# A state-space scan whose drives are built another way: turned and scaled u in the first chunk, GpSimd in the state buffer in the second

## The chip, the cores and the metric

The kernel runs on the 8 cores of one Trainium2 chip as one program. Each pair of cores has one of the four batch rows; each core returns 256 of its 512 tokens. The time is in microseconds of device time of the slowest core. Before the change it was 214.32 us (median of 3 runs, 213.87 to 215.16).

The engines are named as the profile names them: PE (TensorE, matmuls and transposes), DVE (VectorE), ACT (ScalarE), POOL (GpSimd), SP (which only issues DMAs here). SBUF is the state buffer, PSUM holds the results of PE in 8 banks of 512 float32 per partition.

## The reference, cut to what matters

The program is one decoder layer: layer norm and a Mamba block with a residual, then self attention and cross attention, then a mixture of 8 experts. The change lies in the Mamba block's recurrence:

```python
dt = softplus(x_dbl[:, :64] @ W_dt + b_dt)          # [b, l, 256]
A = -exp(A_log)                                      # [256, 16]
def step(h, inp):
    dt_t, B_t, C_t, x_t = inp
    dA  = exp(dt_t[..., None] * A)                   # decay
    dBx = dt_t[..., None] * B_t[:, None, :] * x_t[..., None]   # drive
    h   = dA * h + dBx
    return h, sum(h * C_t[:, None, :], axis=-1)
y = (ys + xc * Dp) * silu(z);  out = y @ W_out
```

With u = dt * x, the drive of state n is u times row n of B. Channels (256) are partitions in two tiles (d), time runs along the free axis, and the 16 states are taken in 8 pairs.

## The kernel before, in words

**Tiling.** Time is two chunks c of 256 tokens (two tiles t of 128). `order` lists 16 steps (c, p): chunk 0 with pairs p = 0..7, then chunk 1. One step handles 128 partitions x 1024 elements (2 channel tiles, 2 states, 256 times).

**One step, by engine.** ACT computes the decays into `dA` (four exponentials, L633; first column zero, which cuts the scan between states). The drives come from PE: ACT and POOL each write two of four diagonal matrices with B on the diagonal (`diag`, L649 and L502, a ring of 3), and `drive` (L1193) multiplies the turned u (`uT`, time on partitions) by them, in a ring of two PSUM bank pairs. DVE runs `scan` (L868), one instruction over 128x1024 from `dA` and PSUM into `hs`. PE spreads row n of C over all partitions (`spread_c`, L1210), and DVE multiplies `hs` by it (`weigh`, L885, from `hs` and PSUM into `wy`, a ring of 3). The sum over states is shared by PE (`sum_states`, an identity matmul into PSUM bank 5, L1223) and POOL (`add_states`, L520, into `ysum`), which PE adds at the end of a chunk (L1230).

**Between the chunks.** POOL multiplies the last state of chunk 0 by the first decay of chunk 1 (`carry_state`, L525), and PE adds this `carried` column to the drive of chunk 1 in PSUM by an extra small matmul for each channel tile (L1198).

**Order.** Each engine has one in-order queue, written out by hand; semaphores with counted steps join them. DVE's queue is: scan of the next step, then weigh of this one; between them stand `steps_dt(1)` (softplus sum and u of chunk 1, L849, L852, L860) after the scan of step (0, 1), then `gate_y(0)`, `residual1(0)` and `attn_xn(0)` in chunk 1. After the last weigh: an add of its two halves (L972), then `gate_y(1)` (L894), the output projection, the norm and the attention projections. POOL's queue also has `late_constants`, fills that attention needs later, spread over the steps. `keep_busy` issues matmuls on zeros (L1103) whose result nobody reads.

## Time and profile before

| quantity | value |
|---|---|
| median of 3 runs | 214.32 us |
| the profiled execution itself | 213.58 us |
| its span on the slowest core | 211.5 us (cores 209.0 to 211.5) |
| busy: PE, DVE, ACT, POOL | 189.7, 129.5, 113.2, 50.8 us |
| scans L868, weighs L885 | 36.5 us in 16, 19.1 us in 16 |

The profile shows one core, the slowest. Between the first instruction and the last lie 211.5 us, and about 2.1 us of the execution's own time lie outside them. Busy time says how long instructions stood on an engine; the idle time before an instruction names the engine that released it. The program has three parts in time: the front (to about 25 us), the scan stage (25 to 90 us) and attention with the experts (90 us to the end).

### The profile page before, as it was taken

The page shows a single profiled execution, that of the slowest core. Times are in us where ns is not written, and L with a number is a line of the kernel's source. Part 1 is how long each engine was busy: PE and PEld are TensorE (multiplying, and loading weights), DVE is VectorE, ACT ScalarE, POOL GpSimd, SP SyncE. Part 2 cuts the span into 40 slices and gives each one's busy share as a digit, 9 for nine tenths or more (in the row PEclk, how much of TensorE's full clock was granted, in tenths as well). Part 3 has the DMA queues.
Part 4 walks back from the last instruction along what each step waited for, and adds up shares of the span by engine and source line. Part 5 has one row for each costly group of instructions (what it writes and reads, how often), then busy time and mean ns, then how long its engine had stood idle before and what let it go on. Part 6 is the DMA issues. An engine that isn't in the chain of part 4 may idle for free.

```text
span 211.5 us, 3449 instructions; the slowest of 8 cores (209.0 to 211.5 us)
## 1 busy us (share of the span) xinstructions
PE 189.7 (90%) x1250; PEld 123.9 (59%) x1250; DVE 129.5 (61%) x240; ACT 113.2 (54%) x249; POOL 50.8 (24%) x93
## 2 busy tenths in 40 slices
PE   7899957997699997897998999988899889999994
PEld 2545745655576875445664555534344455799994
DVE  2786798999958999964678974111693235211112
ACT  3579996396636441005785757832435731635350
POOL 6002414999993662700400000000000000000000
PEclk9999996999979999999999999999999999999999
DMA  4730000000004990145200000000000000000000
GB/s 86 185 138 0 3 3 0 0 2 0 0 3 163 291 335 7 32 56 51 55 19 1 1 4 1 3 0 0 3 2 2 3 0 3 0 0 0 3 2 25
DMA packets 5561, 7.84 MB, mean 37 GB/s; under 512 B 2255, under 2 KB 5161, under 8 KB 5161
## 3 DMA queue, kind: packets, MB, share of 16 engines
q1 hardware_dynamic: 5545, 7.63, 14.3%
q8 instruction: 10, 0.16, 0.3%
q14 instruction: 6, 0.05, 0.1%
HBM read 6.36 MB, written 0.13 MB: 31 GB/s over the span
## 4 chain that ended last, share of the span: by engine, by line
PE 58%; DVE 22%; POOL 6%; ACT 6%; issue 5%; DMA 1%; DVEq 0%; POOLq 0%; ACTq 0%
PE ps L1193 7%; PE ps L1564 7%; PE ps L1557 7%; DVE hs L868 6%; PE ps L1103 5%; DVE wy L885 3%; DVE negm L996 3%; PE ps L1339 3%; PE ps L1408 3%; PE ps L1223 3%; POOL ysum L520 2%; PE ps L1394 2%; PE ps L1365 2%; PE ps L1416 2%; DMA x_tok<-in_x 1%
## 5 line engine op out<-in xcount | busy, mean ns | idle before, releaser
L1193 PE MATMUL ps<-diag,uT 128*128 128x256 f32 x128 | 37.6, 423 | 2.9 <-POOL diag L502 2.9
L868 DVE TENSOR_TENSOR_SCAN hs<-dA,ps 128x1024 f32<-128x1024 f32 x16 | 36.5, 2283 | 5.6 <-PE ps L1193 5.4
L633 ACT ACTIVATE dA<-dts,a_neg 128x255 f32<-128x255 f32 x64 | 27.1, 494 | 10.0 <-DVE hs L868 10.0
L1103 PE MATMUL ps<-busy 128*128 128x512 bf16 x97 | 27.2, 405 | 1.2 <-DVE dA L816 1.2
L1193 PEld LDWEIGHTS ps<-diag,uT 128*128 128x128 f32 x128 | 23.6, 204 | 7.3 <-POOL diag L502 3.8
L520 POOL TENSOR_TENSOR ysum<-ysum,wy 128x512 f32<-128x512 f32 x16 | 20.4, 1272 | 9.7 <-DVE wy L885 8.8
L996 DVE TENSOR_REDUCE negm<-ps 128x1 f32<-128x384 f32 (+1 forms) x32 | 18.6, 619 | 4.1 <-PE ps L1366 3.9
L798 ACT ACTIVATE wy<-ps,cols 128x256 f32<-128x256 f32 x32 | 13.1, 469 | 13.0 <-PE ps L1564 11.3
L885 DVE TENSOR_TENSOR wy<-hs,ps 128x1024 f32<-128x1024 f32 x16 | 19.1, 1197 | 0.0
L756 ACT ACTIVATE hs<-ps 128x896 f32<-128x896 f32 x16 | 14.6, 915 | 7.1 <-PE ps L1396 7.0
L1564 PEld LDWEIGHTS ps<-w,wy 128*128 128x128 f32 x128 | 16.3, 192 | 0.8 <-issue 0.2
L1089 DVE SCALAR_TENSOR_TENSOR late<-ps,wte,late 128x128 f32<-128x128 f32 x16 | 4.9, 347 | 19.2 <-PE ps L1564 19.2
L1564 PE MATMUL ps<-w,wy 128*128 128x128 f32 x128 | 16.5, 276 | 0.0
L1103 PEld LDWEIGHTS ps<-busy 128*128 128x128 bf16 x97 | 9.4, 102 | 11.6 <-issue 4.1
L1557 PE MATMUL ps<-late,w 128*128 128x256 f32 x64 | 16.1, 382 | 0.0
L502 POOL TENSOR_TENSOR diag<-ident,bt 128x256 f32<-128x256 f32 x16 | 10.2, 641 | 24.7 <-ACT bt L608 14.8
L1014 DVE COPY spa<-ps 128x256 f32<-128x256 f32 x8 | 3.4, 425 | 15.8 <-PE ps L1514 9.3
L649 ACT ACTIVATE diag<-ident,bt 128x128 f32<-128x128 f32 x32 | 10.9, 388 | 2.9 <-PE ps L1193 2.8
L1210 PE MATMUL ps<-bcs,select 96*128 96x256 bf16 x32 | 6.1, 272 | 6.6 <-DVE wy L885 6.6
L1223 PE MATMUL ps<-wy,ident 128*128 128x512 f32 x22 | 11.5, 610 | 0.4 <-DVE wy L885 0.4
L1557 PEld LDWEIGHTS ps<-late,w 128*128 128x128 f32 x64 | 11.2, 191 | 1.1
L1365 PE MATMUL ps<-k_stack,q_stack 89*128 89x384 bf16 (+1 forms) x32 | 10.3, 356 | 0.4 <-DVE negm L996 0.2
(231 smaller groups left out, 299.3 us busy)
## 6 DMA issues: line engine op xcount, KB each, us to landing
w<-in_w SPq DMA_DIRECT2D x2, 2048.0 KB
mats<-in_mats SPq DMA_DIRECT2D x1, 1028.0 KB, 8.0
k_stack<-parts_k SPq DMA_DIRECT2D x11, 64.0 KB
k_stack<-parts_k SPq DMA_DIRECT2D x9, 38.5 KB
x_tok<-in_x SPq DMA_DIRECT2D x2, 128.0 KB, 2.9
w_in<-in_w_in SPq DMA_DIRECT2D x2, 128.0 KB, 3.2
rows<-in_rows SPq DMA_DIRECT2D x1, 196.0 KB, 7.9
out_x<-late SPq DMA_DIRECT2D x2, 64.0 KB, 1.6
```

What stands on the lines that cost most here:

```text
L520: pool_summed.by(pool.tensor_tensor(ysum[:, :, :], so_far, new, ALU.add), (c, p, n))
L633: last = nc.scalar.activation(dA[:, order.index((c, p)) % DA_RING, d, n, 1:CH], dts[:, c, d, 1:CH], ACT.Exp, scale=a_neg[:, d, 2 * p + n:2 ...
L756: probs.by(nc.scalar.activation(pth[:, h % PT_RING, :], psf[:, at:at + CAUSAL], ACT.Exp, scale=SCALE), h)
L868: last = nc.vector.tensor_tensor_scan(hs[:, p, :, :, :].rearrange("p d n t -> p (d n t)"), dA[:, k % DA_RING, :, :, :].rearrange("p d n t ...
L885: weighed.by(nc.vector.tensor_tensor(wy[:, k % W_RING, :, :, :].rearrange("p d n t -> p d (n t)"), hs[:, p, :, :, :].rearrange("p d n t -> ...
L996: s_max.by(nc.vector.tensor_reduce(negm[:, h // GH, i, h % GH:h % GH + 1], ps[:, n % MAX_RING, 0:CH + P * (i + 1)].unsqueeze(1), AX.X, ALU ...
L1103: mm(ps[:, bank, :], busy[:, 0:P], busy[:, :], start=True, stop=True)
L1193: last = mm(bank[:, :, tile(t)], uT[:, c, t, tile(d)], diag[:, k % DIAG_RING, 2 * t:2 * t + 2, :].rearrange("p n t -> p (n t)"), start=Tru ...
L1223: last = mm(two(ps[:, 5, :]), ident[:, :], wy[:, order.index((c, p)) % W_RING, :, n, :], start=(p == 0 and n == 0), stop=(p == PAIRS - 1 a ...
L1365: mm(ps[:, n % MAX_RING, 0:w], q_stack[0:KMAX, h, tile(i)], k_stack[0:KMAX, h, 0:w], start=True, stop=False)
L1557: up_ps.by(mm(ps[:, n // 2 % 4, chunk(n % 2)], w1[:, e, tile(f)], fxnT[:, :], start=True, stop=True), (e, f))
L1564: last = mm(ps[:, 4 + e % 2, tile(t)], h1[:, (e * FC + f) % H1_RING, tile(t)], w2[:, e, f, :], start=(f == 0), stop=(f == FC - 1))
```

## The change

- Chunk 0: no diagonals. POOL multiplies tile 0 of the turned u by the two B columns of a pair (`scale_turned`, 128x512), ACT does so for tile 1 (two 128x256 copies with a scale); both write into `hs[p]`. PE turns these back with eight 128x128 transposes into PSUM, and the scan reads PSUM as before.
- Chunk 1: PE spreads the two B rows of a pair over the partitions (`spread_b`, bank 7), ACT copies them into `hs[p]` (128x512), POOL multiplies them by u for each channel tile (two 128x512), and adds the carried column (128x4). The scan of chunk 1 reads `dA` and `hs`, both in SBUF, and writes `hs` in place. The carry matmuls go, as do the turning of u and `project_b` for chunk 1.
- Off DVE: the relu of chunk 1 goes to ACT (`relu_steps`), its sum and product to POOL (`second_steps`), three of five instructions of `bc_parts(1)` to POOL (`split_bc1`), the normalisation of chunk 0 to POOL (`attn_xn0`), and the add after the last weigh goes; that weigh is issued in two halves.
- State sums: PE sums state 0 of every pair and both states of pairs 5 to 7; POOL sums state 1 of pairs 0 to 4, with four adds per chunk.
- POOL's fills stand ahead of the scan stage (`wide_constants`) or behind step (1, 4) and (1, 5) (`picks_q`, `picks_k`); the large weight loads on SP, which wait for the last of them but these, are so released early. `gate_y(0)` and `residual1(0)` stand one step earlier, `values(0)` behind `residual1(1)`.

```diff
+            def scale_turned(p):
+                pool.wait_ge(xp_sb.sem, xp_sb.at((0, "b1")))
+                pool.wait_ge(ut_sb.sem, ut_sb.at("ut"))
+                scaled_sb[0].by(pool.tensor_tensor(scaled(p)[:, 0, :, :], uT[:, 0, 0, :].unsqueeze(1).to_broadcast([P, 2, DI]),
+                                                   bt[:, 0, p, 0, :].unsqueeze(2).to_broadcast([P, 2, DI]), ALU.mult), p)
...
+            def drive(p):       
+                pool.wait_ge(b_sb.sem, b_sb.at(p))
+                pool.wait_ge(dt1_sb.sem, dt1_sb.at("u"))
+                b_rows = hs[:, p, 1, :, :]
+                times = lambda d: u[:, 1, d, :].unsqueeze(1).to_broadcast([P, 2, CH])
+                pool_drive.by(pool.tensor_tensor(hs[:, p, 0, :, :], b_rows, times(0), ALU.mult), (p, 0))
+                pool.wait_ge(pool_drive.sem, pool_drive.at((p, 0)))
+                pool_drive.by(pool.tensor_tensor(b_rows, b_rows, times(1), ALU.mult), (p, 1))
+                pool.wait_ge(pool_drive.sem, pool_drive.at((p, 1)))
+                pool.wait_ge(carry.sem, carry.at(p))
+                pool_drive.by(pool.tensor_tensor(hs[:, p, :, :, 0], hs[:, p, :, :, 0], carried[:, p, :, :], ALU.add), (p, "carried"))
...
+            def b_rows_copy(p):
+                act.wait_ge(b_ps.sem, b_ps.at(p))
+                act.wait_ge(weighed.sem, weighed.at((0, p)))
+                act.wait_ge(carry.sem, carry.at(p))
+                b_sb.by(nc.scalar.copy(hs[:, p, 1, :, :].rearrange("p n t -> p (n t)"), ps[:, B_BANK, :]), p)
...
             def scan(c, p):
...
+                states = hs[:, p, :, :, :].rearrange("p d n t -> p (d n t)")
+                if c:
+                    dve.wait_ge(pool_drive.sem, pool_drive.at((p, "carried")))
+                    driven = states
+                else:
+                    dve.wait_ge(drive_ps.sem, drive_ps.at(p))
+                    driven = psf[:, drive_bank(c, p) * BANK:(drive_bank(c, p) + DT) * BANK]
+                scanned.by(nc.vector.tensor_tensor_scan(states, dA[:, k % DA_RING, :, :, :].rearrange("p d n t -> p (d n t)"),
+                                                        driven, 0.0, ALU.mult, ALU.add), (c, p))
...
-                if s == (0, 0):
-                    steps_dt(1)
                 weigh(*s)
...
-            weighed.by(nc.vector.tensor_tensor(last_w[:, :, 0, :], last_w[:, :, 0, :], last_w[:, :, 1, :], ALU.add), "added")
...
+                for t in (1, 0):
+                    pe.wait_ge(scaled_sb[t].sem, scaled_sb[t].at(p))
+                    for d in range(DT):
+                        for n in range(2):
+                            at = n * CH + t * P
+                            last = tr(ps[:, drive_bank(0, p) + d, at:at + P], scaled(p)[:, t, n, tile(d)])
...
-        PE_SUMS = {(c, p): (0,) if (c, p) == order[-1] else (0, 1) if p == PAIRS - 1 else (0,) if p % 2 == 0 else () for c, p in order}
+        PE_SUMS = {(c, p): (0,) if p < 5 else (0, 1) for c, p in order}
```

POOL's queue in the middle of chunk 1, before (`diag` is the ring of diagonals, `ysum` the running sum over states, `wy` the weighed states):

```order
L502 TENSOR_TENSOR diag<-ident,bt 128x256
L520 TENSOR_TENSOR ysum<-ysum,wy 128x512
L502 TENSOR_TENSOR diag<-ident,bt 128x256
L520 TENSOR_TENSOR ysum<-ysum,wy 128x512 x2
L502 TENSOR_TENSOR diag<-ident,bt 128x256
L520 TENSOR_TENSOR ysum<-ysum,wy 128x512 x4
```

and now, the steps (1, 2) and (1, 3) of the same queue (`hs` the states' buffer, here holding drives; `uT` here is the running sum):

```order
L537 TENSOR_TENSOR hs<-hs,u 128x512
L539 TENSOR_TENSOR hs<-hs,u 128x512
L542 TENSOR_TENSOR hs<-hs,carried 128x4
L530 TENSOR_TENSOR uT<-uT,wy 128x512
L556 TENSOR_SCALAR xc<-x,amv,ars 128x128 x2
L537 TENSOR_TENSOR hs<-hs,u 128x512
L539 TENSOR_TENSOR hs<-hs,u 128x512
L542 TENSOR_TENSOR hs<-hs,carried 128x4
L530 TENSOR_TENSOR uT<-uT,wy 128x512
```

A step of POOL's queue grew from one diagonal and one or two adds to two products, a small add, and in pairs 1 to 4 one sum.

DVE's queue at the start of the scan stage, before (`hs` is written by scans, `wy` by weighs):

```order
L868 SCALAR_TENSOR_TENSOR hs<-dA,ps 128x1024 x2
L849 TENSOR_SCALAR dts<-ps,cols 128x256 x2
L852 TENSOR_TENSOR dts<-dts,spa 128x512
L860 TENSOR_TENSOR u<-dts,xc 128x512
L885 TENSOR_TENSOR wy<-hs,ps 128x1024
L868 SCALAR_TENSOR_TENSOR hs<-dA,ps 128x1024
```

and now, at the seam of the two chunks (from the weigh of (0, 6) to the scan of (1, 2)):

```order
L943 TENSOR_TENSOR wy<-hs,ps 128x1024
L926 SCALAR_TENSOR_TENSOR hs<-dA,hs 128x1024
L943 TENSOR_TENSOR wy<-hs,ps 128x1024
L926 SCALAR_TENSOR_TENSOR hs<-dA,hs 128x1024
L943 TENSOR_TENSOR wy<-hs,ps 128x1024
L952 TENSOR_TENSOR yz<-ps,sz 128x512
L926 SCALAR_TENSOR_TENSOR hs<-dA,hs 128x1024
```

The four instructions of chunk 1's steps are gone from DVE's queue between the second scan and the first weigh, and from (1, 0) on the scans read `dA` and `hs` instead of `dA` and PSUM.

## Rows read from the trace of the kernel before

**Rows 1.** Busy time by stretch: all engines, times in parentheses are instruction counts.
```profile
core 1: us, PE busy (x) PEld busy (x) DVE busy (x) ACT busy (x) POOL busy (x), PEclk, DMA share, GB/s
25.05:46.06 21.01, 16.59 (x74) 12.65 (x73) 19.98 (x14) 15.97 (x46) 12.79 (x14) 0.92 0.00 1
46.06:89.48 43.42, 37.88 (x177) 27.13 (x176) 39.09 (x31) 19.35 (x51) 29.61 (x45) 0.96 0.31 101
```

**Rows 2.** Timeline, DVE: start us, us, instruction, what ended its idle time before.
```profile
25.05 4.65 DVE L868 TENSOR_TENSOR_SCAN hs<-dA,ps 128x1024 f32<-128x1024 f32 x2 [0.49 <-PE ps L1193]
29.62 0.85 DVE L849 TENSOR_SCALAR dts<-ps,cols 128x256 f32<-128x256 f32 x2
31.30 0.69 DVE L860 TENSOR_TENSOR u<-dts,xc 128x512 f32<-128x512 f32 x1
31.91 1.21 DVE L885 TENSOR_TENSOR wy<-hs,ps 128x1024 f32<-128x1024 f32 x1
...
40.56 2.28 DVE L868 TENSOR_TENSOR_SCAN hs<-dA,ps 128x1024 f32<-128x1024 f32 x1
42.75 1.20 DVE L885 TENSOR_TENSOR wy<-hs,ps 128x1024 f32<-128x1024 f32 x1
43.87 2.28 DVE L868 TENSOR_TENSOR_SCAN hs<-dA,ps 128x1024 f32<-128x1024 f32 x1
46.06 1.20 DVE L885 TENSOR_TENSOR wy<-hs,ps 128x1024 f32<-128x1024 f32 x1
...
60.53 2.29 DVE L868 TENSOR_TENSOR_SCAN hs<-dA,ps 128x1024 f32<-128x1024 f32 x1 [2.42 <-PE ps L1193]
...
87.16 2.32 DVE L885 TENSOR_TENSOR wy<-hs,ps 128x1024 f32<-128x1024 f32 x2
89.52 0.74 DVE L972 TENSOR_TENSOR wy<-wy 128x512 f32<-128x512 f32 x1
...
91.78 0.69 DVE L894 TENSOR_TENSOR yz<-ps,sz 128x512 f32<-128x512 f32 x1 [0.74 <-PE ps L1223]
```

**Rows 3.** Timeline, POOL: the first three diagonals (two windows), and a sum in chunk 0.
```profile
20.06 0.65 POOL L502 TENSOR_TENSOR diag<-ident,bt 128x256 f32<-128x256 f32 x1 [14.84 <-ACT bt L608]
...
20.67 1.63 POOL L502 TENSOR_TENSOR diag<-ident,bt 128x256 f32<-128x256 f32 x2
...
41.70 1.27 POOL L520 TENSOR_TENSOR ysum<-ysum,wy 128x512 f32<-128x512 f32 x1
```

**Rows 4.** Single lines of the program: duration min/median/max in ns, first and last start.
```profile
L502 POOL TENSOR_TENSOR diag<-ident,bt x16: 605/612/1056, 20.1 to 78.4; 128x256 f32<-128x256 f32 x16
...
L520 POOL TENSOR_TENSOR ysum<-ysum,wy x16: 1263/1271/1296, 37.9 to 88.4; 128x512 f32<-128x512 f32 x16
...
L525 POOL TENSOR_TENSOR carried<-first_decay,hs x8: 193/199/207, 51.2 to 61.6; 128x4 f32<-128x4 f32 x8
```

**Rows 5.** Timeline, DVE: the u product of chunk 0 and the copy behind it.
```profile
20.27 0.98 DVE L856 SCALAR_TENSOR_TENSOR u<-dts,cols,xc 128x512 f32<-128x512 f32 x1
22.00 0.69 DVE L955 COPY uT<-ps 128x512 f32<-128x512 f32 x1 [0.75 <-PE ps L1098]
```

**Rows 6.** Timeline, ACT: the first two sets of four exponentials.
```profile
20.60 1.69 ACT L633 ACTIVATE dA<-dts,a_neg 128x255 f32<-128x255 f32 x4
22.77 1.69 ACT L633 ACTIVATE dA<-dts,a_neg 128x255 f32<-128x255 f32 x4
```

**Rows 7.** PE by stretch: busy, granted clock (1.00 is 2.4 GHz).
```profile
29.50:33.20 3.70, 0.01 (x1) 1.00 0.00 0
33.20:37.10 3.90, 3.83 (x11) 0.56 0.00 0
```

**Rows 8.** Timeline, PE: drives at half and full clock, a turn of u, sums over states.
```profile
33.50 3.63 PE L1193 MATMUL ps<-diag,uT 128*128 128x256 f32 x8
38.05 1.89 PE L1193 MATMUL ps<-diag,uT 128*128 128x256 f32 x8
39.78 0.60 PE L1098 MATMUL ps<-ident,u 128*128 128x128 f32 x4
...
64.84 1.88 PE L1223 MATMUL ps<-wy,ident 128*128 128x512 f32 x4
```

More of the change, by code:

```diff
@@ L300, in decoder_kernel @@
         a_rstd = sig("a_rstd", [(c, s) for c in chunks for s in ("ln", "exp")])
-        a_xn = sig("a_xn", [(c, t) for c in chunks for t in range(CT)])
+        a_xn = [sig(f"a_xn{c}", [(c, t) for t in range(CT)]) for c in chunks]
         axnt_ps = sig("axnt_ps", chunks)
@@ new lines, in second_steps, with attn_xn0 @@
+            def second_steps():
+                pool.wait_ge(relu1.sem, relu1.at(DT - 1))
+                pool.wait_ge(soft.sem, soft.at((1, "ln")))
+                dt1_sb.by(pool.tensor_tensor(dts[:, 1, :, :], dts[:, 1, :, :], spa[:, :, :], ALU.add), "dt")
+                pool.wait_ge(dt1_sb.sem, dt1_sb.at("dt"))
+                pool.wait_ge(silu.sem, silu.at(("x", 1, 1)))
+                dt1_sb.by(pool.tensor_tensor(u[:, 1, :, :], dts[:, 1, :, :], xc[:, 1, :, :], ALU.mult), "u")
+            def attn_xn0():
+                pool.wait_ge(a_rstd.sem, a_rstd.at((0, "exp")))
+                pool.wait_ge(pe_summed.sem, pe_summed.at((0, PAIRS - 1)))
+                for t in range(CT):
+                    a_xn[0].by(pool.tensor_scalar(axn[:, t, :], x1[:, t, :], amv[:, t, 0:1], ars[:, t:t + 1], ALU.subtract, ALU.mult), (0, t))
@@ L641, in first_decays @@
                 decay0.by(last, "d0")
-            def diagonal(c, p):
-                act.wait_ge(consts.sem, consts.at("ident"))
-                act.wait_ge(xp_sb.sem, xp_sb.at((c, "b1")))
-                if back(c, p, DIAG_RING):
-                    act.wait_ge(drive_ps.sem, drive_ps.at(back(c, p, DIAG_RING)))
-                for n in range(2):
-                    last = nc.scalar.activation(diag[:, order.index((c, p)) % DIAG_RING, 2 + n, :], ident[:, :], ACT.Copy, scale=bt[:, c, p, 1, n:n + 1])
-                diags[1].by(last, (c, p))
             def ctx_copy():
@@ L978, in _ @@
             residual1(1)
-            attn_xn(1)
+            values(0)
+            attn_xn1()
             split_rest("q", ps[:, 0, 0:NQ], "bq1")
@@ L1427, in _ @@
             pick("k1", 0)
+            pe.wait_ge(v_sb.sem, v_sb.at(("v", CT - 1)))
             pick("q", 1)
```

387 lines of the change are left out of this document (199 added, 188 removed).

## The prediction

> **What bounds the kernel now.** I read the busy time by stretch first, then the timelines of DVE, POOL and PE through the scan stage, then single lines. From 25.05 to 89.48 us DVE is the engine that is nearly full: 19.98 of 21.01 us in the first part, 39.09 of 43.42 in the second, while POOL is busy for 12.79 and 29.61 [rows 1]. A plain step is one scan and one weigh: from the scan at 40.56 to the scan at 43.87 are 3.31 us, of which a scan takes 2.2 and a weigh 1.1 on DVE's clock of starts [rows 2]. What is over: 2.29 us from 29.62 to 31.91 for chunk 1's steps on DVE, and waits for PE's drives, the longest 2.42 us before the scan at 60.53 [rows 2]. What follows the stage waits for its last sum: DVE's gate at 91.78, 2.30 us after the last weigh ended (87.16 + 2.32 = 89.48) [rows 2].
>
> **Chunk 0, up to the end of scan (0, 5).** The turned u is in SBUF at 22.69 (22.00 + 0.69) [rows 5]. Before, the diagonals were ready by then and PE could start. Now the scaling follows it. ACT is at the exponentials of the first two steps: two sets at about 1.6 us each from 20.2 end at 23.5 [rows 6]; two copies of 128x256 at 0.42 (a quarter of 1.69) make 24.3. POOL's product of 128x512 takes 1.27 us [rows 4], so 24.0. Then 8 transposes: four took 0.60 [rows 8], eight about 1.1, to 25.4. The first scan, at 25.05 before, starts 0.35 us later. Two scans, then the first weigh: 25.4 + 4.4 = 29.8 against 31.91, since the 2.29 us are gone. Four weighs and four scans more: 29.8 + 4 x 3.3 = 43.0; I take 43.2 against 46.06 (its weigh starts where scan (0, 5) ended) [rows 2]: **-2.8 us**.
>
> This holds if the drives keep up. PE's step is a spread (0.4), 8 transposes (1.1) and one sum of 128x512 (0.94, half of the 1.88 for two) [rows 8]: 2.4 us of 3.3. PE ran at half clock (0.56 on average) from 33.20 to 37.10, after 3.70 us with 0.01 us of work, and 8 drive matmuls then took 3.63 instead of 1.89 us [rows 7, 8]. After the change PE also waits there, for the first weigh, so the half clock comes again; a step at half clock, 4.8 us, is over 3.3. Bounds 0 to 1.5 us (one step's excess); I take 0.2, already in the 43.2, as the drives run two steps ahead.
>
> The other edits of this part cost nothing: POOL's fills run between 8 and 18 us, where it stood idle for 14.84 us [rows 3]; PE's spreads of B and ACT's copies of them stand beside DVE's work; POOL's second steps (two products, 2.7 us) end near 33, and chunk 1's first exponential is wanted after 43.
>
> **Chunk 1: what POOL now has to do.** POOL sums state 1 of pair 4 after its weigh (44.3), to 45.6, and carries two pairs (0.2 each) [rows 4]; the first drive starts at 46.0. From there its queue holds: eight drives of two 128x512 products at 1.27, one 128x4 add at 0.20 and three waits on its own results at about 0.08 (2.98 each, 23.8 together); four sums at 1.34 with their wait (5.4); two carries (0.5) [rows 4]; and two 128x128 subtract-and-multiply for the norm, which POOL does not show: between a 128x4 (0.20) and a 128x256 (0.65) [rows 3, 4], 0.35 each, 0.7. Sum 30.4 us. Alone that fits beside DVE.
>
> **But the scan of chunk 1 reads two operands in SBUF.** Here is what DVE and POOL do when both read SBUF in that way. The first diagonal ran from 20.06 for 0.65. DVE's u product, two SBUF inputs, started at 20.27 and took 0.98 instead of the 0.69 of the product of the same size at 31.30; counted back from its end (21.25), its work began at 20.56, when the diagonal was all but over [rows 2, 3, 5]. The second diagonal started at 20.67; with a third of 0.61 it took 1.63, so 1.056 is its own, the maximum of its line, against a median of 0.612: its work began at 21.11 (20.67 + 1.056 - 0.612), when DVE was all but over [rows 3, 4]. So the two did not share, each waited out the other, and only some 0.14 us of start-up overlapped each way (20.71 - 20.56, 21.25 - 21.11). The control: the sum at 41.70 (1.27) lies beside a scan (2.28) and a weigh (1.20) that have one operand in PSUM, and none is longer [rows 2, 3]. In chunk 1 every scan now has the first form, every POOL instruction above reads SBUF.
>
> The Trainium skill says the same of all such instructions ("SBUF — State Buffer", "Who interferes with whom"): a VectorE instruction with two SBUF inputs contends with a GpSimd instruction that reads SBUF, and the later one stands still until the other is through. By that rule the scan behaves like the u product and the time is the forecast's; taken for a trait of that one instruction, which is all that the rows show, the time is the first rival's.
>
> So scans and POOL's queue add up from 46.0 on: 8 x 2.28 = 18.2, plus 30.4, less 16 changes of hand at 0.14 (2.2): 46.4 us. POOL never lacks work in it: B copies on ACT lie four steps ahead, and the last scan comes after all of POOL's queue but the fills. The last scan ends at 92.4. Weighs lie beside POOL; only the last two are left, 1.1 + 1.2: 94.7, against 89.48: **+5.2 us** on DVE, which holds the gain of 2.8 in it.
>
> **The end of the stage.** Before, the gate followed the last weigh by 2.30 us, with the 0.74 of the add. Now the add is gone, but PE has four sums after the weigh of (1, 6), which ends at 93.5: 4 x 0.94 gives 97.3 at full clock. Bounds: 95.7 if only the last sum is left behind the last half weigh (94.7 + 1.0), 100.7 at half clock (4 x 1.8, by the 3.63 to 1.89 of the drives). PE has long idle stretches in chunk 1, but the busy matmuls, the sums of pair 5 and the projection of keys stand just ahead; I take 97.5. Gate at 97.5 against 91.78: **+5.7 us**. Behind it the same chain runs as before: 0 taken, 0.5 either way. POOL's fills for the attention stand behind its last sum, near 91, and are read only after the gate, the projection and the second norm.
>
> Sum: 213.58 (the profiled execution; span 211.5 and 2.1 around it) + 5.7 = 219.3. The median of the runs lies 0.7 above that execution, so 220.0 us.
>
> **Rivals.**
> *No exclusion between this scan and POOL.* For it: only one pair of instructions in the trace shows the exclusion, and none is a scan; a scan spends twice the time per element of a product (2.2 for 1024 against 1.1 for the weigh), so its reads are sparse. Against it: the u product and the diagonal waited for each other in full. Then DVE is the bound: from 43.2, ten scans (22.0), ten weighs (11.0), gate and first residual (1.8) end the last scan at 78.0; POOL's last drive is ready by 75.1 and does not matter. Two weighs to 80.3, PE's four sums from 79.1 to 82.9: 8.9 earlier than 91.78. 213.6 - 8.9 + 0.7 = **205.4 us**: faster.
>
> *They share.* If the scan leaves every second slot to POOL, POOL runs at half speed in seven scans: its queue ends at 46.0 + 30.4 + 8.0 = 84.4, the last scan 86.7, weighs 89.0, sums 91.6: 0.2 before 91.78, **214.1 us**, no change. For it speaks only the scan's slow pace; the trace shows no such sharing.
>
> *The clock at the end.* With the exclusion, and PE at half clock through the four sums and a step's excess in chunk 0: 3.2 + 1.5 more, **224.7 us**. It is the upper end of the forecast.
>
> **How the numbers follow.** Forecast with its upper end 0.80; no exclusion 0.14; sharing 0.06. The forecast's own range is 216 (POOL's products a tenth cheaper in the stage, -2.4, and the 95.7 end, -1.8) to 225. The range given reaches down to the sharing case: 213.5 to 225: the forecast's 0.80 and the sharing case's 0.06, less some 0.04 by which the forecast's case itself may miss. A measurement of this kernel can tell 0.5% (1.1 us) from no change: below 213.2 is faster, above 215.4 slower. Faster 0.15, same 0.05 (sharing, mostly), slower 0.80.
>
> **What would show it.** Right: in chunk 1 POOL's products of 128x512 fall into two kinds, 1.27 and up to 3.4 us (a scan's 2.2 on top), or the scans do (2.3 and up to 3.5), while in chunk 0 both stay single; the steps from (1, 4) on are over 6 us from scan to scan; DVE's longest waits name POOL's 128x4 add; the last weigh ends near 95 and the gate starts near 97.5; scan (0, 5) ends near 43. Wrong: scans at 2.28 beside products at 1.27 in chunk 1, and steps of 3.3 us. The chunk 0 term is wrong if the first weigh starts after 31 or DVE waits for transposes; the end term if PE's clock is low from 92 on.

## The result, and the profile after

The changed kernel takes 221.69 us (median of 4 runs, 221.62 to 222.06), the kernel before 214.19 us beside it (213.87 to 215.16). The ratio is 1.0345, with a 95% interval of 1.0315 to 1.0375: slower, by 7.5 us. The forecast was 220.0 us, in a range of 213.5 to 225. The profiled execution took 221.62 us, with a span of 219.7 us on the slowest core. Some executions fall in a slower state, in which the cores of one half of the chip have a lower granted clock; all ratios here are of the other runs alone.

From the page, the costliest groups of the scan stage (columns: line, engine, operation, count | busy us, mean ns | idle us before, and what ended it), with the slices of granted clock and the shares of the last chain:

```profile
PEclk9999679999955857699999999999999999999999
...
PE 51%; DVE 17%; POOL 15%; ACT 7%; issue 6%; DMA 2%; SPq 1%; DVEq 0%; POOLq 0%; ACTq 0%
...
L926 DVE TENSOR_TENSOR_SCAN hs<-dA,hs 128x1024 f32<-128x1024 f32 x8 | 24.1, 3016 | 5.6 <-POOL hs L542 5.6
...
L1259 PE MATMUL ps<-bcs,select 96*128 96x256 bf16 x32 | 7.2, 314 | 23.9 <-DVE wy L943 23.8
...
L926 DVE TENSOR_TENSOR_SCAN hs<-dA,ps 128x1024 f32<-128x1024 f32 x8 | 18.1, 2278 | 4.1 <-PE ps L1149 4.1
...
L943 DVE TENSOR_TENSOR wy<-hs,ps 128x1024 f32<-128x1024 f32 x15 | 17.9, 1194 | 0.0
L539 POOL TENSOR_TENSOR hs<-hs,u 128x512 f32<-128x512 f32 x8 | 17.7, 2208 | 0.6
...
L537 POOL TENSOR_TENSOR hs<-hs,u 128x512 f32<-128x512 f32 x8 | 12.1, 1516 | 0.7 <-ACT hs L680 0.7
```

The scans stand in two groups. Those with one operand in PSUM (`hs<-dA,ps`) take 2278 ns, as in [rows 2]. Those with both in SBUF (`hs<-dA,hs`) take 3016 on average and wait 5.6 us for POOL besides. POOL's products, 128x512 as the sums of [rows 4] are, take 2208 and 1516 ns on average instead of 1271. The weighs, which read PSUM, are at 1194 in both chunks. POOL has 15% of the chain that ended last. PE waits 23.9 us for weighs, and the clock digits show what comes of it: of slices of 5.5 us each, the 12th to 17th (60.4 to 93.4 us) have 5, 5, 8, 5, 7, 6, and the 5th and 6th 6 and 7.

How one instruction waits out another is seen in the timelines of the stage (start us, us, instruction, idle before). DVE:

```profile
26.63 4.47 DVE L926 TENSOR_TENSOR_SCAN hs<-dA,ps 128x1024 f32<-128x1024 f32 x2 [4.09 <-PE ps L1149]
...
44.24 1.20 DVE L943 TENSOR_TENSOR wy<-hs,ps 128x1024 f32<-128x1024 f32 x1
...
51.97 2.28 DVE L926 TENSOR_TENSOR_SCAN hs<-dA,hs 128x1024 f32<-128x1024 f32 x1
...
72.51 3.28 DVE L926 TENSOR_TENSOR_SCAN hs<-dA,hs 128x1024 f32<-128x1024 f32 x1
...
76.83 2.32 DVE L926 TENSOR_TENSOR_SCAN hs<-dA,hs 128x1024 f32<-128x1024 f32 x1
...
83.50 3.25 DVE L926 TENSOR_TENSOR_SCAN hs<-dA,hs 128x1024 f32<-128x1024 f32 x1 [3.23 <-POOL hs L542]
...
89.54 3.25 DVE L926 TENSOR_TENSOR_SCAN hs<-dA,hs 128x1024 f32<-128x1024 f32 x1 [1.68 <-POOL hs L542]
92.72 1.19 DVE L943 TENSOR_TENSOR wy<-hs,ps 128x1024 f32<-128x1024 f32 x1
94.16 1.28 DVE L940 TENSOR_TENSOR wy<-hs,ps 128x512 f32<-128x512 f32 x2 [0.26 <-PE ps L1259]
...
99.54 0.69 DVE L952 TENSOR_TENSOR yz<-ps,sz 128x512 f32<-128x512 f32 x1 [3.69 <-PE ps L1283]
```

POOL:

```profile
47.76 1.27 POOL L537 TENSOR_TENSOR hs<-hs,u 128x512 f32<-128x512 f32 x1 [0.67 <-ACT hs L680]
...
52.11 3.21 POOL L539 TENSOR_TENSOR hs<-hs,u 128x512 f32<-128x512 f32 x1
...
72.39 1.26 POOL L539 TENSOR_TENSOR hs<-hs,u 128x512 f32<-128x512 f32 x1
73.73 2.06 POOL L542 TENSOR_TENSOR hs<-hs,carried 128x4 f32<-128x4 f32 x1
...
83.35 1.26 POOL L530 TENSOR_TENSOR uT<-uT,wy 128x512 f32<-128x512 f32 x1
84.56 3.26 POOL L537 TENSOR_TENSOR hs<-hs,u 128x512 f32<-128x512 f32 x1
```

Take the scan that starts at 72.51. It ends at 75.79; counted back by its own 2.28 it began to work at 73.51, when the product from 72.39 (to 73.65) was all but over. Then the 128x4 add, 0.20 us of work, is issued at 73.73 and stands until 75.79, where the scan ends. The scan at 83.50 waits out the sum issued at 83.35 (to 84.61), and the product at 84.56 waits out the scan (86.75) and then works its 1.27. So a scan costs POOL 1.9 to 2.0 of its 2.28 us, and a POOL instruction under way costs the scan 0.8 to 1.1 us.

The scans at 51.97 (2.28 us) and 76.83 (2.32 us) also have both operands in SBUF and are not longer. Each started as a POOL instruction was ending, and the POOL instruction behind it waited instead: the product at 52.11 took 3.21 us. So a scan with two SBUF operands is not slower by itself; it is longer only where it comes second.

### The profile page after: what moved, and what is told of

Same layout as the page of the kernel before. It is cut to its first block, busy times and chain, and to the rows that moved or that the text cites. A ratio compares the mean times of both kernels' runs of the same rounds, so it can differ in the third digit from the quotient of the medians.

```text
span 219.7 us, 3299 instructions; the slowest of 8 cores (217.3 to 219.7 us)
## 1 busy us (share of the span) xinstructions
PE 181.1 (82%) x1178; PEld 110.9 (50%) x1178; DVE 130.4 (59%) x231; ACT 114.4 (52%) x240; POOL 78.6 (36%) x106
## 4 chain that ended last, share of the span: by engine, by line
PE 51%; DVE 17%; POOL 15%; ACT 7%; issue 6%; DMA 2%; SPq 1%; DVEq 0%; POOLq 0%; ACTq 0%
POOL hs L539 7%; PE ps L1618 7%; PE ps L1611 6%; PE ps L1154 6%; DVE hs L926 5%; POOL hs L537 4%; DVE negm L1047 3%; PE ps L1392 3%; PE ps L1461 3%; PE ps L1283 3%; PE ps L1149 3%; PE ps L1418 2%; PE ps L1447 2%; DVE wy L943 2%; PE ps L1469 2%
## 5 line engine op out<-in xcount | busy, mean ns | idle before, releaser
L926 DVE TENSOR_TENSOR_SCAN hs<-dA,hs 128x1024 f32<-128x1024 f32 x8 | 24.1, 3016 | 5.6 <-POOL hs L542 5.6
L1259 PE MATMUL ps<-bcs,select 96*128 96x256 bf16 x32 | 7.2, 314 | 23.9 <-DVE wy L943 23.8
L1283 PE MATMUL ps<-wy,ident 128*128 128x512 f32 x44 | 24.4, 671 | 0.0
L926 DVE TENSOR_TENSOR_SCAN hs<-dA,ps 128x1024 f32<-128x1024 f32 x8 | 18.1, 2278 | 4.1 <-PE ps L1149 4.1
L1259 PEld LDWEIGHTS ps<-bcs,select 96*128 96x128 bf16 x32 | 2.7, 108 | 31.8 <-issue 31.6
L943 DVE TENSOR_TENSOR wy<-hs,ps 128x1024 f32<-128x1024 f32 x15 | 17.9, 1194 | 0.0
L539 POOL TENSOR_TENSOR hs<-hs,u 128x512 f32<-128x512 f32 x8 | 17.7, 2208 | 0.6
L680 ACT COPY hs<-ps 128x512 f32<-128x512 f32 x8 | 4.7, 587 | 19.3 <-PE ps L1270 19.3
L1149 PE MATMUL ps<-ident,hs 128*128 128x128 f32 x68 | 11.9, 327 | 2.5 <-ACT hs L686 1.8
L537 POOL TENSOR_TENSOR hs<-hs,u 128x512 f32<-128x512 f32 x8 | 12.1, 1516 | 0.7 <-ACT hs L680 0.7
L1149 PEld LDWEIGHTS ps<-ident,hs 128*128 128x128 f32 x68 | 9.9, 171 | 4.3 <-issue 2.6
```

Source lines behind the costliest of these rows:

```text
L537: pool_drive.by(pool.tensor_tensor(hs[:, p, 0, :, :], b_rows, times(0), ALU.mult), (p, 0))
L539: pool_drive.by(pool.tensor_tensor(b_rows, b_rows, times(1), ALU.mult), (p, 1))
L926: scanned.by(nc.vector.tensor_tensor_scan(states, dA[:, k % DA_RING, :, :, :].rearrange("p d n t -> p (d n t)"), driven, 0.0, ALU.mult, AL ...
L943: weighed.by(nc.vector.tensor_tensor(wy[:, k % W_RING, :, :, :].rearrange("p d n t -> p d (n t)"), hs[:, p, :, :, :].rearrange("p d n t -> ...
L1149: return nc.tensor.transpose(to, src, ident[0:n, 0:n])
L1283: last = mm(two(ps[:, 5, :]), ident[:, :], wy[:, order.index((c, p)) % W_RING, :, n, :], start=(p == 0 and n == 0), stop=(p == PAIRS - 1 a ...
```

## Does the exclusion cost it, and does it need both operands in SBUF?

**The scan's operand in PSUM.**

```diff
-                    driven = states
+                    driven = psf[:, 2 * BANK:(2 + DT) * BANK]
```

> The changed kernel, but the scans of chunk 1 read their second operand from PSUM banks 2 and 3 (the drives of step (0, 7), so the states of chunk 1 are other numbers); GpSimd still makes all drives in hs, and the scans still wait for them. Theory 1 (a scan with two SBUF operands and a GpSimd instruction that reads SBUF shut each other out): scans fall from 3.0 us on average to 2.28 and GpSimd's products to 1.27, the gate comes near 85 instead of 99.5 us, 207.5 us in all (205.5 to 209.5). Theory 2 (GpSimd's products are slow and late by themselves, since they work in place on the states' buffer): products stay at up to 3.2 us, 221 to 222 us.

Measured: 211.69 us (211.0 to 212.53), ratio to before 0.9838 (0.9801 to 0.9875). POOL's products and their order are those of the kernel after; the chunk 1 scans read two banks of PSUM instead, so the drives don't enter the states. Its groups by line:

```profile
L926 DVE TENSOR_TENSOR_SCAN hs<-dA,ps 128x1024 f32<-128x1024 f32 x16 | 36.4, 2279 | 4.1 <-PE ps L1149 4.1
...
L537 POOL TENSOR_TENSOR hs<-hs,u 128x512 f32<-128x512 f32 x8 | 10.2, 1272 | 1.4 <-ACT hs L680 1.4
L539 POOL TENSOR_TENSOR hs<-hs,u 128x512 f32<-128x512 f32 x8 | 10.1, 1265 | 0.6
```

All sixteen scans take 2279 ns, all products 1265 to 1272, and the wait on POOL's add is gone. Theory 1 holds: one operand's place is worth 10.0 us (221.69 - 211.69; 10.9 by the two ratios to the kernel before on the same chips). Without the exclusion the rest of the change gains about 3.5 us on the kernel before. The time lies 4 us above the expected 207.5, and the gate came at 90.00 instead of near 85. In chunk 1 DVE waited for PE three times: 2.96 us before the residual of chunk 0, where PE's granted clock was 0.59 (64.7 to 69.5), 1.15 before the last weigh and 3.69 before the gate. The first of them:

```profile
68.89 0.42 DVE L957 TENSOR_TENSOR x<-x_tok,ps 128x256 f32<-128x256 f32 x1 [2.96 <-PE ps L1302]
```

PE's list is taken up below.

**Another buffer, still SBUF.** The kernel above changes two things at once: the operand leaves SBUF, and the scan no longer works in place in the buffer that POOL writes.

```diff
-                    driven = states
+                    driven = dts[:, :, :, :].rearrange("p c d t -> p (c d t)")
```

> The kernel after, but chunk 1's scans take the step sizes (another SBUF buffer of 128x1024, that nothing writes by then) as their second operand in place of the drives that GpSimd made; the drives are made and waited for as before. What is left out: the drives of chunk 1 do not enter its states. Theory 1 (VectorE and GpSimd keep each other out whenever the scan has both operands in SBUF, in whatever buffer): scans of 3.25 us, products of 3.1 us, gate of chunk 1 at 99.5 us, 221.5 us (220.5 to 222.5), as the kernel after. Theory 2 (the price comes of scanning in place, in the state buffer that GpSimd writes at the same time): scans of 2.28 us, products of 1.27 us, gate at 90 us, 211.7 us (210.7 to 213), as with the operand in PSUM.

Measured: 222.04 us (221.89 to 222.17), ratio 1.0339 (1.0307 to 1.0371), the kernel after again. By line:

```profile
L926 DVE TENSOR_TENSOR_SCAN hs<-dA,dts 128x1024 f32<-128x1024 f32 x8 | 24.1, 3011 | 7.3 <-POOL hs L542 7.3
...
L539 POOL TENSOR_TENSOR hs<-hs,u 128x512 f32<-128x512 f32 x8 | 17.7, 2208 | 0.6
```

3011 against 3016 ns, and 2208 against 2208. Of these two buffers it doesn't matter which one it is, nor that it is written at the same time; that both operands lie in SBUF does. The Trainium skill says in the place that the prediction weighed ("SBUF — State Buffer", "Who interferes with whom") that a VectorE instruction with two SBUF inputs contends with a GpSimd instruction that reads SBUF. The traces agree: up to 3.42 us for a scan of 2.28 in the kernel after.

**The same scan in the kernel before.**

```diff
-                                                    psf[:, bank * BANK:(bank + DT) * BANK], 0.0, ALU.mult, ALU.add)
+                                                    hs[:, p, :, :, :].rearrange("p d n t -> p (d n t)") if c else psf[:, bank * BANK:(bank + DT) * BANK],
+                                                    0.0, ALU.mult, ALU.add)
```

> The kernel before, but the scans of chunk 1 read their second operand from hs in place instead of the drives in PSUM (so their states are other numbers); PE's drives are still made and waited for. Theory 1: the exclusion moves into the kernel before; GpSimd has some 15 us of diagonals and sums in chunk 1, of which some 12 us fit beside weighs and the other work of VectorE, the rest and the awkward starts cost 3 to 5 us: 218 us (216 to 220), scans of up to 3.5 us. Theory 2 (only the changed kernel's queue is slow): 214.2 us, scans at 2.28.

Measured: 221.38 us (221.09 to 221.58), ratio 1.0282 (1.0249 to 1.0316): 6.3 us slower than the kernel before beside it, which had 215.09. I had expected 4, since POOL has less to do here in chunk 1 (29.61 us busy [rows 1], 33.37 from 44.24 to 90.00 in the kernel with the operand in PSUM). By line:

```profile
L868 DVE TENSOR_TENSOR_SCAN hs<-dA,hs 128x1024 f32<-128x1024 f32 x8 | 20.5, 2562 | 6.2 <-PE ps L1194 6.2
...
L502 POOL TENSOR_TENSOR diag<-ident,bt 128x256 f32<-128x256 f32 x16 | 14.2, 893 | 24.8 <-ACT bt L608 14.4 <-DVE wy L886 6.2 <-PE ps L1194 4.1
```

The scans are only 0.28 us longer on average, 2.2 us in all. What I had left out is the way round. A blocked POOL hands PE the diagonals late (893 ns on average, 641 in the kernel before) and PE makes the drives late: chunk 1's scans wait 6.2 us for PE, where they waited 3.7 in the kernel before. POOL's last sum is late too, and the last gate waits 2.41 us instead of the 0.74 of [rows 2]. These three are 6.4 of the 6.6 us by which the stretch from first scan to last gate grew (25.99 to 99.33, against 25.05 to 91.78). Most of the price of the exclusion is paid here by whoever waits for the engine that was blocked.

**Less work on POOL, same exclusion.** The second product of each pair is cut to 128x16, so that nearly all of channel tile 1's drives go into the states without their factor u.

```diff
-                pool_drive.by(pool.tensor_tensor(b_rows, b_rows, times(1), ALU.mult), (p, 1))
+                pool_drive.by(pool.tensor_tensor(b_rows[:, :, 0:8], b_rows[:, :, 0:8], times(1)[:, :, 0:8], ALU.mult), (p, 1))
```

> The changed kernel, but GpSimd's second product of each pair in chunk 1 is cut to 8 of 256 times (so the drives of channel tile 1 are mostly the plain B rows); everything else stands. Theory 1 (scans and GpSimd's queue add up): 8 products less 1.0 us each, 8 us less: 213.5 us (212 to 215.5). Theory 2 (the scan itself is slower when both operands are in SBUF, 3.25 instead of 2.28, whatever GpSimd does): steps stay at 4.4 us or more, 219 to 222 us.

Measured: 215.16 us (214.63 to 216.1), ratio 1.0008 (0.9984 to 1.0032): 6.5 us off the 221.69 (7.2 by the ratios), for eight products of 1.05 us less (8.4 us). Most of the work taken off POOL comes out of the time, as theory 1 says: POOL's work and the scans add up. (The time is at the slow end of its range, 212 to 215.5.) The small instructions show best what is waited for:

```profile
L539 POOL TENSOR_TENSOR hs<-hs,u 128x16 f32<-128x16 f32 x8 | 5.5, 687 | 0.6
L561 POOL TENSOR_TENSOR carried<-first_decay,hs 128x4 f32<-128x4 f32 x8 | 3.5, 460 | 0.0
L542 POOL TENSOR_TENSOR hs<-hs,carried 128x4 f32<-128x4 f32 x8 | 3.5, 434 | 0.6
```

A 128x4 add takes 200 ns alone ([rows 4]) and 434 on average here, because single ones stand 2.06 us; the 128x16 products are 222 ns in the median and 2084 at most.

## Where the other misses came from

**The first scan.** It started at 26.63, not 25.4. In the kernel after, PE turns pair 0 from 24.58 in 1.94 us:

```profile
24.58 1.94 PE L1149 MATMUL ps<-ident,hs 128*128 128x128 f32 x8 [1.79 <-ACT hs L686]
```

The edit puts five matmuls on constants ahead of it:

```diff
             project_dt(1)
+            keep_busy(5, 4)
             drive(0)
```

> The kernel after, with five matmuls on constants (128x512, bf16) put on TensorE ahead of the turns of pair 0. Nothing is left out. Theory 1 (the first scan is late because TensorE had stood idle and turns at half clock, 8 turns in 1.94 us instead of 1.04, for pairs 0 and 1): the turns of pair 0 take about 1.0 us, the first scan starts about 1 us sooner, at 25.5 us instead of 26.63, and VectorE, which sets the pace in chunk 0, hands that on: scan (0,5) ends about 1 us sooner, GpSimd's first product starts sooner by the same or less, and the time is 220.6 us (219.8 to 221.4). Theory 2 (the first scan waits for the two scalings, 2.50 us on ScalarE, not for the clock): first scan at 26.4 us or later and 221.5 us (221 to 222.3).

Measured: 221.14 us (220.96 to 222.14), ratio to before 1.0305 (1.0247 to 1.0364); that lies in the ranges of both theories, and between this and the kernel after the runs can't tell, but the traces can. PE of this kernel:

```profile
22.74 1.25 PE L1154 MATMUL ps<-busy 128*128 128x512 bf16 x5
24.58 1.06 PE L1149 MATMUL ps<-ident,hs 128*128 128x128 f32 x8 [0.59 <-ACT hs L686]
```

and of its DVE:

```profile
25.74 4.46 DVE L926 TENSOR_TENSOR_SCAN hs<-dA,ps 128x1024 f32<-128x1024 f32 x2 [3.20 <-PE ps L1149]
...
88.68 3.26 DVE L926 TENSOR_TENSOR_SCAN hs<-dA,hs 128x1024 f32<-128x1024 f32 x1 [1.67 <-POOL hs L542]
...
94.04 1.28 DVE L940 TENSOR_TENSOR wy<-hs,ps 128x512 f32<-128x512 f32 x2 [0.99 <-PE ps L1259]
...
99.41 0.69 DVE L952 TENSOR_TENSOR yz<-ps,sz 128x512 f32<-128x512 f32 x1 [3.69 <-PE ps L1283]
```

The turns start at the same time, so ACT's scaling is not what changed; they run at 2.4 GHz instead of 1.2, the first scan is 0.89 us sooner (25.74), and the last scan still has 0.86 of it (88.68 against 89.54). Then it is lost: the last weigh waits 0.99 for PE's row broadcast, and the gate comes at 99.41, 0.13 sooner. The other cores say the same of the start: in the kernel after four of the eight turned pair 0 at half clock and waited 4.08 us or more for it, the other four waited 3.20; with the busy matmuls none waited over 3.20. For the start theory 1 holds, it was the clock; its time, 220.6, left out what happens at the end.

**The B rows one step earlier.**

```diff
-B_AHEAD = 4
+B_AHEAD = 5
```

> The kernel after with the B rows of chunk 1 spread and copied five steps ahead instead of four. Nothing is left out. Theory 1 (the chain on GpSimd and VectorE in chunk 1 starts when the first product can start, which waits for the B rows' copy): the first product of chunk 1 starts up to 0.7 us sooner than 47.76 us, no more since GpSimd's own list holds it then, the gate at 99.0 us and 221.3 us (220.8 to 221.8). Theory 2 (the copy is what keeps it a whole step late): first product at 44.5 us, gate up to 3 us sooner, 219 us (218.3 to 220).

Measured: 221.08 us (220.72 to 221.15), ratio 1.0278 (1.0253 to 1.0303). POOL's first product starts at 47.06 (0.70 sooner, with no wait), the last scan at 88.77 (0.77 sooner), the gate at 99.47 (0.07 sooner). So the copy costs 0.7 us of the start, POOL's own list the rest, as theory 1 says. This gain too ends at PE: the last weigh waits 0.97 us for its row broadcast.

**The end of the stage.** Two gains of 0.8 us that both vanish between the last scan and the gate say that PE's list is the bound there.

```diff
-                if s == order[-3] or s == order[-2]:
-                    keep_busy(5, 1)
```

> The kernel after without the five busy matmuls in each of steps (1,5) and (1,6). Nothing is left out. Theory 1 (what follows the last scan is bound by TensorE's queue, which the busy matmuls of 2.34 and 1.24 us lengthen): the last sums start sooner, the gate of chunk 1 starts up to 2 us before 99.54 us, at 97.5 to 98.5, and the time is 220.0 us (219.3 to 221). Theory 2 (the busy matmuls only fill waits; without them the sums run at half clock, 0.90 us each instead of 0.49): the gate stays at 99.5 us or moves behind it, and the time is 221.7 to 223 us.

Measured: 220.32 us (219.91 to 221.32), ratio 1.0264 (1.0204 to 1.0325): 1.4 us off. PE after the change, at the end of the stage:

```profile
88.01 0.59 PE L1259 MATMUL ps<-bcs,select 96*128 96x256 bf16 x2 [5.14 <-DVE wy L943]
88.39 2.34 PE L1154 MATMUL ps<-busy 128*128 128x512 bf16 x5
90.53 2.50 PE L1283 MATMUL ps<-wy,ident 128*128 128x512 f32 x4
92.87 0.59 PE L1328 MATMUL ps<-axnT,mats 128*128 128x256 f32 x2
93.30 0.61 PE L1330 MATMUL ps<-mats,axnT 128*128 128x128 f32 x4
...
93.97 1.24 PE L1154 MATMUL ps<-busy 128*128 128x512 bf16 x5
95.04 1.02 PE L1290 MATMUL ps<-uT,ident 128*128 128x512 f32 x2
95.90 3.60 PE L1283 MATMUL ps<-wy,ident 128*128 128x512 f32 x8
```

and without the two groups of busy matmuls:

```profile
87.37 0.59 PE L1259 MATMUL ps<-bcs,select 96*128 96x256 bf16 x2 [4.88 <-DVE wy L943]
87.75 3.62 PE L1283 MATMUL ps<-wy,ident 128*128 128x512 f32 x4
91.16 1.06 PE L1328 MATMUL ps<-axnT,mats 128*128 128x256 f32 x2
92.02 1.06 PE L1330 MATMUL ps<-mats,axnT 128*128 128x128 f32 x4
...
94.20 3.60 PE L1283 MATMUL ps<-wy,ident 128*128 128x512 f32 x8
```

In the kernel after PE has no gap from 88.01 to the gate. It had idled 5.14 us before that and started at half clock, so the five busy matmuls took 2.34 us, the second five 1.24. Without them the sums and projections do run at half clock (3.62, 1.06 and 1.06), but the last eight matmuls start at 94.20 instead of 95.90 and the gate at 97.83. Of these 1.7 us, 0.64 were there before the edit could act (87.37 against 88.01), so the cleaner measure is the stretch from the start of the last scan to the gate: 8.93 us on this core and 8.15 or 8.16 on the other seven, against 9.66 to 10.22 in the kernel after. Theory 1; theory 2 was right about the clock on this core and wrong about what weighs more.

## A version without the exclusion

If the scan's operand has to come from PSUM, the way of chunk 0 (scale the turned u, turn it back on PE) can serve both chunks. POOL then scales 128x512 once a pair and sums state 1 of pairs 0 to 5; the carry is added by matmuls as before. Two more things change with it: the busy matmuls of the last steps are gone, as in the last experiment, and PE adds POOL's sum one step later.

```diff
-                if c:
-                    dve.wait_ge(pool_drive.sem, pool_drive.at((p, "carried")))
-                    driven = states
-                else:
-                    dve.wait_ge(drive_ps.sem, drive_ps.at(p))
-                    driven = psf[:, drive_bank(c, p) * BANK:(drive_bank(c, p) + DT) * BANK]
+                dve.wait_ge(drive_ps.sem, drive_ps.at((c, p)))
+                driven = psf[:, drive_bank(c, p) * BANK:(drive_bank(c, p) + DT) * BANK]
...
+                            last = tr(ps[:, drive_bank(c, p) + d, at:at + P], scaled(p)[:, t, n, tile(d)])
+                        if c and t == 0:
+                            last = mm(bank[:, :, 0:1], ident[:, :], carried[:, p, d, :], start=False, stop=True, skip_group_check=True)
```

> The changed kernel with chunk 1 made like chunk 0: its u is turned by PE, GpSimd and ScalarE scale it by the B columns into hs, PE turns it back into PSUM (eight transposes) and adds the carried column by a small matmul; scans read PSUM; GpSimd sums state 1 of pairs 0 to 5; no busy matmuls in the last steps. Nothing is left out. Theory 1: no scan has two SBUF operands, VectorE is the bound from the end of scan (0, 5) on (34.8 us to the last scan), 206 us (204 to 209). Rival: PE becomes the bound (about 2.8 us a step at full clock, 5 at half clock): 211 to 216 us.

Measured: 211.48 us (211.21 to 211.76), ratio 0.9827 (0.9798 to 0.9855). What this kernel and the next two leave out, though their expectations say nothing is: the carry took the place of the drive of each pair's first state at chunk 1's first time step, instead of being added to it, which changes the numbers of one column. All scans take 2279 ns, as theory 1 says, but its time, 206 us, is missed and the rival's range (211 to 216) is met: DVE waits for PE. The gate of chunk 0 waited 1.11 us for it and the first residual 2.82; there PE ran at half clock (four matmuls of the sum from 65.48 took 3.42 us, 1.88 in [rows 8]). The last gate is at 89.22.

**The tile under the carry turned by a product** with the identity instead of a transpose; otherwise the same:

```diff
-                            last = tr(ps[:, drive_bank(c, p) + d, at:at + P], scaled(p)[:, t, n, tile(d)])
+                            to, src = ps[:, drive_bank(c, p) + d, at:at + P], scaled(p)[:, t, n, tile(d)]
+                            last = mm(to, src, ident[:, :], start=True, stop=True) if c and t == 0 else tr(to, src)
```

> Both chunks' drives made by scaling turned u and turning it back (GpSimd scales the first tile, ScalarE the second), the carry added by matmuls into PSUM as in the kernel before, the tile that it is added to turned by a product with the identity; GpSimd sums state 1 of pairs 0 to 5. All scans read one operand in PSUM. Theory 1 (only the in-place scans lock VectorE and GpSimd against each other): no scan over 2.35 us, no GpSimd product over 1.4 us, gate of chunk 1 at 89 to 90 us, and 211.5 us (210.5 to 212.5), faster than before. Theory 2 (GpSimd's products as such cost the time, wherever the scan reads): with 16 scalings of 1.04 us and 10 sums GpSimd is as busy as in the kernel after, so scans of 3 us and over, and 218 us or more.

Measured: 214.49 us (213.04 to 215.23), ratio 0.9975 (0.9944 to 1.0006): 3 us over the one above. A product stands as two matmuls in the profile, a transpose as one, so PE's turns and carries of a step take 1.70 us (56.01 to 57.71 on core 3) instead of 1.19 (54.24 to 55.43 on core 3 of the kernel above). The gate of chunk 0 now waits 2.02 us on all eight cores, where it waited 1.11 on all eight. On the slowest core PE also came out of a gap at half clock (four turns from 64.38 in 1.06 us instead of 0.60) and DVE waited longer for it:

```profile
59.86 0.69 DVE L934 TENSOR_TENSOR yz<-ps,sz 128x512 f32<-128x512 f32 x1 [2.02 <-PE ps L1262]
...
71.96 0.42 DVE L939 TENSOR_TENSOR x<-x_tok,ps 128x256 f32<-128x256 f32 x1 [4.80 <-PE ps L1281]
```

On core 1, whose span is 5.9 us shorter, the second wait is 1.64; on the other six it is 3.17 to 3.28. So the theory on scans and POOL held (no scan over 2.29), and the time was missed because PE has more to do in each step, and its half clock then costs more at the seam of the chunks. The waits there are removable.

**The waits at the seam taken out.** The gate of chunk 0 goes behind the next scan, PE's projection for it ahead of the broadcast that waits for a weigh, and the busy matmuls go ahead of the first turn.

```diff
             project_dt(1)
+            keep_busy(5, 4)
...
+                if s == (1, 1):
+                    gate_y(0)
                 weigh(*s)
-                if s == (1, 0):
-                    gate_y(0)
...
+                if s == (1, 1):
+                    project_out(0)
                 if nxt(*s):
                     spread_c(*nxt(*s))
...
-                if s == (1, 1):
-                    project_out(0)
```

> As both chunks turned, with three moves: the gate of chunk 0 stands behind the scan of (1,2) on VectorE, the output projection of chunk 0 ahead of the row broadcast of (1,2) on TensorE, and five busy matmuls ahead of the turns of pair 0. Nothing is left out. Theory 1 (VectorE sets the pace in both chunks, so its waits of 1.1 us at the gate, 2.8 us at the residual and about 1 us at the first scan come out of the time): gate of chunk 1 at 84.5 to 86 us and 207 us (206 to 208.5). Theory 2 (TensorE's queue bounds the end, since it is busy without a gap from 74 us): the waits move to the last steps, gate at 87.5 to 89 us and 209.5 to 211 us.

Measured: 206.61 us (206.34 to 206.72), ratio 0.9615 (0.9554 to 0.9676), the forecast of theory 1 (207, in a range of 206 to 208.5). What each of the three moves gives was not measured apart. DVE of this kernel at the seam and the end; from the first scan to the last gate it never waits:

```profile
60.22 0.67 DVE L934 TENSOR_TENSOR yz<-ps,sz 128x512 f32<-128x512 f32 x1
...
65.41 0.41 DVE L939 TENSOR_TENSOR x<-x_tok,ps 128x256 f32<-128x256 f32 x1
...
84.64 0.69 DVE L934 TENSOR_TENSOR yz<-ps,sz 128x512 f32<-128x512 f32 x1 [3.06 <-PE ps L1262]
```

**The carry added to both states.**

```diff
-                            to, src = ps[:, drive_bank(c, p) + d, at:at + P], scaled(p)[:, t, n, tile(d)]
-                            last = mm(to, src, ident[:, :], start=True, stop=True) if c and t == 0 else tr(to, src)
-                        if c and t == 0:
-                            bank = ps[:, drive_bank(c, p) + d, :].rearrange("p (n t) -> p n t", n=2)
-                            last = mm(bank[:, :, 0:1], ident[:, :], carried[:, p, d, :], start=False, stop=True, skip_group_check=True)
+                            last = tr(ps[:, drive_bank(c, p) + d, at:at + P], scaled(p)[:, t, n, tile(d)])
+                            if c and t == 0:
+                                last = mm(ps[:, drive_bank(c, p) + d, at:at + 1], ident[:, :], carried[:, p, d, n:n + 1],
+                                          start=False, stop=True, skip_group_check=True)
```

> As both chunks turned with the late gate (206.6 us), but the carry is added by one matmul for each state, right behind the turn of that state's first tile, so that it is added to both states (in the three kernels before, the carry took the place of the drive of the first state at the chunk's first time step). All of the computation is done. The first tile is turned as the second is; 32 column-wide matmuls of 0.14 us instead of 16 of 0.14. Theory 1 (TensorE has idle time in the steps of chunk 1 that takes them): gate of chunk 1 at 84.6 us, 206.6 us (206 to 207.6). Theory 2 (TensorE's queue bounds chunk 1): 0.3 us more for each step, 208.5 to 210 us.

Measured: 208.75 us (206.4 to 209.57), ratio 0.9671 (0.9609 to 0.9733). It leaves nothing of the computation out, and is faster than the kernel before by 3.3%. Its four runs are 206.4, 208.74, 208.75 and 209.57: one at theory 1's time, three at theory 2's. But theory 2's cause, more work on PE, is not there: at full clock the turns and carries of a step take 1.54 us (65.80 to 67.34 on core 0) and took 1.70 in the kernel above (66.13 to 67.83 on its core 0), since the first tile is turned by transposes again. The profiled execution, the slowest of the four, shows what does differ. On core 0 PE waits 1.22 us for a weigh before 69.67, its granted clock stays at 1.00 and DVE waits for nothing in chunk 1 but the last gate (84.10). On core 4 PE waits the same 1.22 us before 70.06, its granted clock from 70 to 76 is 0.50 to 0.52, and DVE waits 0.41, 1.44 and 0.37 us for it; the gate is at 87.00. In the kernel above that gap of PE is 0.64 us on core 0. Why the clock falls on one core and not on the other is open. In the two runs at 208.7 the longest cores (205.8 to 207.0 us) have a granted clock of 0.974 or 0.975; that theirs is the same cause is not shown.

**ScalarE's order at the start.**

```diff
             decays(*order[0])
+            scale_turned(0, 0)
             decays(*order[1])
-            for p in range(3):
-                scale_turned(0, p)
+            scale_turned(0, 1)
+            scale_turned(0, 2)
...
-                if s[1] == 7:
+                if s[1] == 6:
                     add_pool_sum(s[0])
```

> As the kernel with the carry by state, with two moves: ScalarE scales pair 0 between the decays of pair 0 and of pair 1 (before: behind both), and GpSimd's sum of the states is added by TensorE ahead of the sums of pair 6 instead of pair 7. All of the computation is done. Theory 1 (the first scan waits for ScalarE, which is busy with decays until 23.9 us; VectorE sets the pace behind it; the end is TensorE's list): first scan at 25.0 us instead of 26.07, gate of chunk 1 at 82.7 to 83.3 us instead of 84.64, 205.0 us (204.3 to 206). Theory 2 (TensorE turns pair 0 at the same time as before, since GpSimd's or its own work holds it): first scan at 26.0 us, and 0.7 us gained at the end alone, 206 us (205.5 to 206.7).

Measured: 207.05 us (206.76 to 208.43), ratio 0.9650 (0.9608 to 0.9692). The first scan waits 2.42 us for PE on all eight cores, and on most cores of the two kernels above it waited 3.20 (2.5 on the others), so ScalarE had held it by up to 0.8 us. That is the fairer measure: the first scan starts at 24.29 to 25.89, and the same kernel's cores differ by more than the gain. On the slowest core the gate is at 84.40, in the kernel with the carry lost at 84.64: DVE now waits for PE's drives and broadcasts at three places (0.32 to 0.38 us each), which it had not there. On the other cores the gate is at 81.99 to 84.43. Theory 1 holds for the start and not for the end: 205.0 us was too low by 2, and by the ratios 207.05 can't be told from the 206.61 of the kernel with the carry lost. It beats both kernels: by 8.0 us the one before (215.04 beside it), by 14.6 the one after (221.69, on another chip).

## Why the prediction was right, and where it was off

The direction, the mechanism and nearly the size were right, but several terms were off and partly cancelled.

- **Chunk 0: -2.8 us forecast, -1.8 measured** (44.24 against the 46.06 of [rows 2]). ACT's part was on time (24.58 for the first turn, 24.3 forecast). Mis-sized was the price of the 8 transposes, 1.1 us: it was read at full clock from [rows 8], and PE had idled. They took 1.94 on four of the eight cores, the slowest among them, and with full clock 1.06. The prediction had the row of the half clock [rows 7] and applied it to the later steps, not to the first.
- **POOL's first product: 46.0 forecast, 47.76 measured.** 1.04 us are chunk 0's, 0.67 the wait for ACT's copy of the B rows, which was put at nothing "beside DVE's work". On PE's list the spread of B stands behind a spread of C that waits for a weigh, and behind eight transposes: a wait that the prediction put at nothing without following that list.
- **The serial sum: 46.4 us forecast, 44.96 measured** (47.76 to the end of the last scan at 92.72). POOL's own work came to 29.5 us instead of 30.4: a whole drive took 2.84 us (47.76 to 50.60) and not 2.98, while the two subtract-and-multiply took 0.79 each where the scan reads PSUM, not 0.35. The scans added 15.5 instead of 16.0. The last scan's end, forecast at 92.4, is so 0.3 us off, by two misses of opposite sign, which is luck. "Steps from (1, 4) on over 6 us" holds for two of three: 72.51 to 76.83 is 4.32, then 6.67 and 6.04. The scan at 72.51 came late, behind a residual that waited 1.61 us for PE, and POOL had by then made most of the next drive.
- **The gate: 97.5 forecast, 99.54 measured**, inside the bounds of 95.7 to 100.7. The weigh of (1, 6) ended at 93.91 (93.5 forecast), and the four sums took 3.60 (3.8 forecast). What was put at nothing stands between them on PE's list: the second five busy matmuls (1.24) and the matmuls that add POOL's sum (1.02), so that the sums began at 95.90. The list is full from 88.01 on, and removing the ten busy matmuls gave 1.4 us. That is the term with the largest error (+2.0), and most of what lifts the time from 220.0 to 221.7.
- **Behind the gate: 0 forecast.** 119.7 us before from gate to end, 120.2 after. The median lies 0.1 above the profiled execution, not the 0.7 that was added.
- **The rivals.** *No exclusion* and *sharing* are out by the trace and by two kernels: with the operand in PSUM the times are 1.27 and 2.28, with it in SBUF, in either buffer, the one that comes second stands (scans of 3.06 to 3.42, a 128x4 add of 2.06), and there is no slower pace of both. The price of the first, 205.4 us, was too low by 6: the kernel without exclusion takes 211.69, since the wait for PE at the seam (2.96 us, half clock) and PE's list at the end come next.

## What to carry to other kernels

Before work is moved to GpSimd to relieve VectorE, look at where VectorE's operands lie in that stage: with both in SBUF the two engines' times added up here, down to the smallest GpSimd instruction, and the engines that waited for GpSimd paid as well. An engine with slack in sum still needs a look at its list at each seam: TensorE came out of several gaps here at 1.2 GHz (after the 5.14 us before 88.01, for one), and its list swallowed two gains of 0.8 us and gave 1.4 us back when ten matmuls left it. Once the exclusion was gone, three moves in the order of the queues (gate behind a scan, projection ahead of a broadcast, busy matmuls ahead of the first turn) took the kernel from 214.49 to 206.61 us, with the same work on VectorE.
